# First chunk ahead of the weight splits, and the reciprocal deviation one slot earlier

**Profile.** How to read it: one execution, slowest core, us unless ns; L and a number is a source line. 1 busy time by engine, 2 the same in 40 slices (tenths; PEclk the granted TensorE clock), 3 DMA queues, 4 the chain that set the end, 5 groups by cost and what they waited for, 6 DMA issues and landing times.

```text
span 2145.9 us, 44877 instructions
## 1 busy us (share of the span) xinstructions
PE 2025.3 (94%) x10800; PEld 1449.4 (68%) x10800; DVE 1644.6 (77%) x3338; ACT 1198.5 (56%) x1737; POOL 925.6 (43%) x904
## 2 busy tenths in 40 slices
PE   2999998999999999999999999998999999999999
PEld 2777777666666577777777777775333347777777
DVE  3777777777777667767758888886677788888887
ACT  3666664555555656666645444444667664454443
POOL 1655555232333356666644444442212234444444
PEclk9999999999999999999999999999999999999999
DMA  4333335223332134344411111112433411111111
GB/s 162 107 104 110 105 103 149 70 80 102 95 98 85 45 112 122 112 117 119 121 40 42 40 49 49 39 45 91 130 106 99 127 36 40 45 44 44 39 49 69
DMA packets 119981, 179.34 MB, mean 84 GB/s; under 512 B 33408, under 2 KB 37856, under 8 KB 119776
## 3 DMA queue, kind: packets, MB, share of 16 engines
q1 hardware_dynamic: 119904, 178.41, 27.5%
HBM read 147.15 MB, written 31.20 MB: 83 GB/s over the span
## 4 chain that ended last, share of the span: by engine, by line
PE 58%; issue 15%; POOL 13%; DVE 9%; ACT 2%; DMA 1%; POOLq 1%; DVEq 1%; SPq 1%; ACTq 0%
PE pair L389 12%; PE pair L391 12%; PE pair L390 11%; POOL h_lo L1305 9%; PE bank L611 4%; PE pair L697 3%; PE pair L719 3%; PE bank L589 2%; PE pair L780 2%; PE bank L389 2%; POOL rstd L1230 1%; DVE rmax L1134 1%; PE bank L391 1%; PE bank L390 1%; PE pair L706 1%
## 5 line engine op out<-in xcount | busy, mean ns | idle before, releaser
L1311 POOL TENSOR_TENSOR h_lo<-hid,h_hi 128x512 fp32r<-128x512 f32 x256 | 333.7, 1304 | 428.4 <-ACT h_hi L873 428.3
L389 PE MATMUL pair<-xnT_hi,w_hi 128*128 (+1 forms) x1056 | 433.2, 410 | 0.8 <-DVE prod L1057 0.8
L1305 POOL TENSOR_TENSOR h_lo<-hid,h_hi 128x512 fp32r<-128x512 f32 x256 | 329.8, 1292 | 228.6 <-ACT h_hi L841 227.3
L391 PE MATMUL pair<-xnT_hi,w_lo 128*128 (+1 forms) x1056 | 418.5, 396 | 0.0
L390 PE MATMUL pair<-xnT_lo,w_hi 128*128 (+1 forms) x1056 | 416.6, 395 | 0.0
L868 ACT ACTIVATE hid<-pair,bias 128x512 f32<-128x512 f32 x256 | 176.5, 689 | 328.1 <-PE pair L391 315.5
L389 PE MATMUL pair<-h_hi,w_hi 128*128 128x512 f32 x784 | 317.9, 405 | 19.1 <-POOL h_lo L1305 9.6
L391 PE MATMUL pair<-h_hi,w_lo 128*128 128x512 f32 x784 | 309.5, 395 | 0.0
L390 PE MATMUL pair<-h_lo,w_hi 128*128 128x512 f32 x784 | 308.2, 393 | 0.0
L1077 DVE TENSOR_SCALAR h_hi<-pair,nb 128x512 fp32r<-128x512 f32 x256 | 191.2, 747 | 83.6 <-PE pair L391 82.7
L1057 DVE SCALAR_TENSOR_TENSOR prod<-pair,bias,wb 128x512 f32<-128x512 f32 x256 | 191.0, 746 | 68.4 <-PE pair L391 55.7
(11 more groups left out here) (164 smaller groups left out, 3246.4 us busy)
## 6 DMA issues: line engine op xcount, KB each, us to landing
wb<-parts_dram SPq DMA_DIRECT2D x512, 128.0 KB, 2.8
wb<-parts_dram SPq DMA_DIRECT2D x128, 256.0 KB, 3.3
parts_dram<-attn_parts SPq DMA_DIRECT2D x96, 256.0 KB, 3.0
attn_q_st<-parts_dram SPq DMA_DIRECT2D x64, 256.0 KB, 2.7
k_one<-parts_dram SPq DMA_DIRECT2D x128, 64.0 KB, 2.4
attn_k_st<-parts_dram SPq DMA_DIRECT2D x32, 256.0 KB, 3.0
stage_w<-in_w_dram SPq DMA_DIRECT2D x32, 130.0 KB, 2.5
stage_w<-in_w_dram SPq DMA_DIRECT2D x6, 512.0 KB, 8.7
```

Of the source, the lines that this page charges most:

```text
L389: eng.matmul(o, w_hi_, v_hi, start=start, stop=False, **kw)
L391: return eng.matmul(o, w_lo_, v_hi, start=False, stop=stop, **kw)
L1305: eng.tensor_tensor(h_lo[:, p % NH0, :], hid[:, unit_of(p) % NHID, :] if p else hs[:, :], h_hi[:, p % NH0, :].bitcast(F32), ALU.subtract). ...
L1311: eng.tensor_tensor(h_lo[:, j % NH1, :], hid[:, j // 2 % NHID, :], h_hi[:, j % NH1, :].bitcast(F32), ALU.subtract).then_inc(lo1p_ready, 1)
```

**Timings so far.**

| what | value |
|---|---|
| median of 3 runs | 2148.38 us |
| the profiled execution's own time | 2147.88 us |
| its span | 2145.9 us |
| TensorE (PE) busy | 2025.3 us, 94% |
| VectorE (DVE) busy | 1644.6 us, 77% |
| ScalarE (ACT) busy | 1198.5 us, 56% |
| GpSimd (POOL) busy | 925.6 us, 43% |
| PE busy in 125.20 to 166.70 us, about one ffn0 chunk | 40.22 of 41.50 us |
| DVE busy in 42.00 to 84.00 us, about the first chunk | 30.19 of 42.00 us |
| a 256 KB transfer, issue to landing | 2.7 to 3.0 us |
| POOL idle ahead of h_lo of slot 1 in one chunk (210.71 us) | 1.21 us |
| POOL rstd in that chunk (211.95 us) | 1.01 us |

**Task.**

```
x = x + 0.5 * ffn0(layernorm(x))      # 32 experts, top 8 by sigmoid, one shared expert, gate * up, down
x = x + attn0(layernorm(x))           # causal softmax, 16 heads of 8
x = x + 0.5 * ffn0(layernorm(x))
x = x + 0.5 * ffn1(layernorm(x))      # 8 experts, top 2, relu
x = x + attn1(layernorm(x))           # relu attention with a norm of its own
x = x + 0.5 * ffn1(layernorm(x))

layernorm(x) = (x - mean) / sqrt(var + 1e-5)
ffn0: logits = x @ Wr + br;  w = top8(sigmoid(logits)) / (sum + 1e-9)
      shared = silu(x @ Wg_s + bg_s) * (x @ Wu_s + bu_s) @ Wd_s + bd_s
      routed = sum_e w_e * (silu(x @ Wg_e + bg_e) * (x @ Wu_e + bu_e) @ Wd_e + bd_e)
```

**Change tried.** The queue of transfers now begins with the first chunk's quarter megabyte of x, the constants and the weight piece that holds the router, and the rest of x and of the pieces follow. The first four splits stand between the prep steps of the first chunk, the other four in its slots 1 to 8. TensorE, ScalarE, VectorE and GpSimd wait for single pieces instead of for everything. The staging buffers move in SBUF, and GpSimd clears `k_one` from its other end. Apart from that, the reciprocal deviation (`rstd`) of the next chunk is made in slot 1 instead of slot 2 of each ffn0 chunk that does not follow attn0 directly.

```diff
 PREP = {
-    "ffn0": ((0, 1, 2, 3, 4, 6, 6, 7), (8, 8, 9, 9, 10, 11, 12, 12, 13, 15, 15)),
+    "ffn0": ((0, 1, 1, 3, 4, 6, 6, 7), (8, 8, 9, 9, 10, 11, 12, 12, 13, 15, 15)),
...
+LOAD_ORDER = (6, 2, 4, 0, 1, 3, 5, 7)
+LOADS_FIRST = {"act": {"hi": (0,), "lgT": (1,), "wT_out": (2, 3)}, "dve": {"lo": (0,), "top_a": (1,), "end": (2, 3)}}
+LOADS_LATER = {"act": {1: 4, 3: 5, 5: 6, 7: 7}, "dve": {2: 4, 4: 5, 6: 6, 8: 7}}
...
             for _, engine, step in prep_table("ffn0", STAGES[0]):
                 if engine == who:
+                    for n in LOADS_FIRST.get(who, {}).get(step, ()):
+                        cut_hi(eng, n) if who == "act" else cut_lo(eng, n)
                     prep(eng, step, Chunk(0, 0))
+            if begin is not None:
+                begin()
...
+        def loaded(blocks):
+
+            return w_lo_done, max(LOAD_ORDER.index(b * P // LOAD) for b in blocks) + 1
+
+        def cut_hi(eng, n):
+
+            _, hi, _, cols = loads[n]
+            eng.wait_ge(w_in[n % 4], 16 * (n // 4 + 1) + (16 * QUAD if n == len(loads) - 1 else 0))
+            eng.activation(hi, stage_w[:, n % 4, 0:cols], ACT.Copy).then_inc(w_hi_done, 1)
+
+        def cut_lo(eng, n):
+
+            _, hi, lo, cols = loads[n]
+            eng.wait_ge(w_hi_done, n + 1)
+            eng.tensor_tensor(lo, stage_w[:, n % 4, 0:cols], hi.bitcast(F32), ALU.subtract).then_inc(w_lo_done, 1)
...
         def pe_ffn0(eng, ch, p):
             base = ROUND + ch.g * NPS
             eng.wait_ge(hid_ready, base + reader(p, NGATE, NPS))
+            if ch.very_first:
+                eng.wait_ge(*loaded([GATE0 + unit_of(p), UP0 + unit_of(p)]))
...
                 if ch.s == 0 and ch.first and p < H:
-                    eng.memset(mem0.k_one[:, p // QUAD, p % QUAD, :].bitcast(F32), 0.0).then_inc(k_zeroed, 1)
+                    if p == H // 2:
+                        eng.wait_ge(w_lo_done, len(loads))
+                        eng.wait_ge(bd_lo_done, 1)
+                        eng.wait_ge(row_in, 16)
+                    i = H - 1 - p
+                    eng.memset(mem0.k_one[:, i // QUAD, i % QUAD, :].bitcast(F32), 0.0).then_inc(k_zeroed, 1)
...
-            eng.dma_start(x[:, :, :], x_in).then_inc(x_in_sem, 16)
-            eng.dma_start(stage_c[:, :], consts[:, 0:C_SEL0]).then_inc(small_in, 16)
...
+            eng.dma_start(x[:, 0:NT, :], x_in[:, 0:NT, :]).then_inc(x_in_sem, 16)
+            eng.dma_start(stage_c[:, :], consts[:, 0:C_SEL0]).then_inc(consts_in, 16)
+            load(0)
+            eng.dma_start(bias[:, :], biases).then_inc(bias_in, 16)
+            for n in range(1, 4):
+                load(n)
+            eng.dma_start(stage_bd[:, :], bd3).then_inc(bd_in, 16)
+            eng.wait_ge(x_in_sem, 16)
+            eng.dma_start(x[:, NT:NB * NT, :], x_in[:, NT:NB * NT, :]).then_inc(x_in_sem, 16)
+            load(4)
+            load(5)
             store_weights(eng, Chunk(0, 0))
             for i in range(NWB):
                 spread(eng, Chunk(0, 0), i)
+            load(6)
+            load(7)
+            eng.dma_start(row[:, :, :], rows).then_inc(row_in, 16)
...
             def begin():
 
                 for n in LOADS_FIRST["dve"]["end"]:
                     cut_lo(eng, n)
                 eng.wait_ge(bd_hi_done, 1)
...
                 if ch.kind == "ffn0":
+                    if ch.very_first and slot in LOADS_LATER["dve"]:
+                        cut_lo(eng, LOADS_LATER["dve"][slot])
                     dve_ffn0(eng, ch, slot)
...
-            eng.wait_ge(const_ready, 2 + E1 + 1)
-            eng.wait_ge(bd_lo_done, 1)
+            eng.wait_ge(const_ready, 2 + E1)
```

More of the change, by code:

```diff
@@ L240, in build @@
         with ExitStack() as part:
-            mem0 = AttnMemory("attn0", sb, part)
-        w1_hi, w1_lo = sb("w1_hi", [P, NW1, P], F32R), sb("w1_lo", [P, NW1, P], F32R)
-        with ExitStack() as part:
             stage_w = sb("stage_w", [P, 4, LOAD], F32, part)
@@ L248, in build @@
             stage_bd = sb("stage_bd", [96, D], F32, part)
+        with ExitStack() as part:
+            mem0 = AttnMemory("attn0", sb, part)
+        w1_hi, w1_lo = sb("w1_hi", [P, NW1, P], F32R), sb("w1_lo", [P, NW1, P], F32R)
         with ExitStack() as part:
@@ L271, in build @@
         neg = cbf[:, C_NEG:C_NEG + P]
-        x_in_sem, small_in = sem("x_in_sem"), sem("small_in")
+        x_in_sem, consts_in, bias_in, bd_in, row_in = map(sem, ("x_in_sem", "consts_in", "bias_in", "bd_in", "row_in"))
         w_in = [sem(f"w_in{i}") for i in range(4)]
@@ L321, in build @@
                 loads.append((src[:, a:b], hif[:, a:b], lof[:, a:b], b - a))
+        loads = [loads[i] for i in LOAD_ORDER]
         areas = scratch.rearrange("g i h r s -> (g i h r s)").bitcast(F32).rearrange(
@@ L410, in prep_table, with run @@
             return put + steps
-        def run(eng, who, prep, tail_, main, between=None):
+        def run(eng, who, prep, tail_, main, between=None, begin=None):
             def body(s, c):
@@ L518, in pe_prep @@
                 eng.wait_ge(xnT_lo_ready, ch.G + 1)
+                if ch.very_first:
+                    eng.wait_ge(*loaded([WR0]))
                 if ch.s == FIRST1 and ch.first:
@@ L537, in pe_prep @@
             if step == "q":
+                if ch.first and ch.ga == 0:
+                    eng.wait_ge(w_lo_done, len(loads))
                 eng.wait_ge(xnT_lo_ready, ch.G + 1)
@@ L556, in down0 @@
                 eng.wait_ge(yT_ready, ch.g)
+            if ch.very_first:
+                eng.wait_ge(*loaded([DOWN0 + unit_of(p)]))
+                eng.wait_ge(bd_lo_done, 1)
             ins = products(eng, bank[5][:, :], w0_hi[:, DOWN0 + unit_of(p), :], w0_lo[:, DOWN0 + unit_of(p), :],
@@ L796, in act_prep @@
                 eng.wait_ge(lgT_ps, ch.gf + 1)
+                if ch.very_first:
+                    eng.wait_ge(bias_in, 16)
                 eng.wait_ge(w_out, 16 * ch.gf)
@@ L911, in dve_prep @@
                     eng.wait_ge(x_done, ONE + ch.G - NB + 1)
+                elif ch.very_first:
+                    eng.wait_ge(x_in_sem, 16)
+                elif ch.before().first:
+                    eng.wait_ge(x_in_sem, 32)
                 for t in range(NT):
@@ L1071, in dve_ffn1 @@
                 if j == 1 and ch.s == FIRST1 and ch.first:
+                    eng.wait_ge(const_ready, 2 + E1 + 1)
                     eng.wait_ge(h_used, ROUND + ch.gf * NPS)
@@ L1441, in _, with load @@
         def _(eng):
-            eng.dma_start(x[:, :, :], x_in).then_inc(x_in_sem, 16)
-            eng.dma_start(stage_c[:, :], consts[:, 0:C_SEL0]).then_inc(small_in, 16)
[L1444 to L1450, removed]
+            def load(n):
+                src, _, _, cols = loads[n]
                 if n >= 4:
@@ L1462, in _ @@
                 spread(eng, Chunk(0, 0), i)
+            load(6)
+            load(7)
+            eng.dma_start(row[:, :, :], rows).then_inc(row_in, 16)
+            eng.wait_ge(zeroed, 2)
+            for i, src in enumerate((mixed_sb, mem0.aT)):
+                eng.dma_start(stacks[i, :, NROW * HD:PC, :], src[:, :]).then_inc(scr_w, 16)
             for s in range(len(STAGES)):
@@ L1490, in _, with begin @@
                 eng.sem_inc(counts, ROUND)
-            eng.wait_ge(small_in, 64)
+            eng.wait_ge(consts_in, 16)
             eng.activation(ident_r[:, :], stage_c[:, C_ID:C_ID + P], ACT.Copy).then_inc(const_ready, 1)
             eng.activation(cbf[:, :], stage_c[:, :], ACT.Copy).then_inc(const_ready, 1)
[L1494 to L1499, removed]
+            def begin():
+                eng.wait_ge(bd_in, 16)
+                eng.wait_ge(w_lo_done, 1)
+                eng.activation(w0_hi[bd_rows, DOWN0 + NP, :], stage_bd[bd_rows, :], ACT.Copy).then_inc(bd_hi_done, 1)
             def main(eng, ch, slot):
                 if ch.kind == "ffn0":
+                    if ch.very_first and slot in LOADS_LATER["act"]:
+                        cut_hi(eng, LOADS_LATER["act"][slot])
                     act_ffn0(eng, ch, slot)
@@ L1509, in main @@
                     act_attn0(eng, ch, slot)
-            run(eng, "act", act_prep, act_tail, main)
+            run(eng, "act", act_prep, act_tail, main, begin=begin)
         @block.vector
@@ L1518, in _, with begin @@
                 eng.sem_inc(counts, ROUND)
-            eng.wait_ge(small_in, 64)
             for e in range(E1):
                 eng.memset(iota8[:, :, e], float(e)).then_inc(const_ready, 1)
[L1522 to L1530, removed]
+            def begin():
+                for n in LOADS_FIRST["dve"]["end"]:
+                    cut_lo(eng, n)
+                eng.wait_ge(bd_hi_done, 1)
+                eng.tensor_tensor(w0_lo[bd_rows, DOWN0 + NP, :], stage_bd[bd_rows, :], w0_hi[bd_rows, DOWN0 + NP, :].bitcast(F32),
+                                  ALU.subtract).then_inc(bd_lo_done, 1)
+                eng.wait_ge(bias_in, 16)
```

(3 more changed lines are left out.)

**Predicted.** TensorE was taken to bound the kernel once it runs, with its gate matmuls starting late. From 2148.4 us, the start took 20.5 and the deviation 12, giving 2115.9, predicted as 2116 us, range 2109 to 2127.

**Outcome.** New time over old: 0.9842, so faster.

The changed kernel takes 2114.86 us (median of 4 runs, 2110.93 to 2118.45) against 2148.01 us before (2147.45 to 2151.19). That is 33.2 us less, a ratio of 0.9842 with a 95% interval of 0.982 to 0.9865. The forecast was 2116 us.

A forecast was written before the change was run, and what follows sets the result against it.

The forecast's parts named there:

- the start: Kernel start up to the first gate matmuls and first chunk: -23.7 + 0.7 + 2.5 = -20.5 us.
- the deviation: ffn0 chunks: power in GpSimd's slot 1 gap, VectorE reaches xnT_lo sooner; some 13 chunks with 0.9 us each, -12 us.
- The start's head start: Before the first chunk's norm: it starts near 4 us instead of 27.69, 23.7 us earlier; path to the gates stays.
- The third subtraction: Between routing weights and first gate: adds about 1.2 us of VectorE, of which some 0.7 shows.
- What the first chunk gives back: Slots 2 to 8: four moved subtractions, 4.9 us of VectorE, three ahead of xnT_lo; 2.5 us reach TensorE.
- The way to the other side: Late transfers (10 us) and splits (10) eat the head start, power delays 15 down products by 1 us: near 2153 us.

The follow-up runs named there:

- the queue freed: Changed kernel with the load of row and the two writes of zeros and ones issued before the routing weights are stored, not after the weight loads; 2114.04 us.

**Why the prediction was right, and where its terms were off.**

The forecast was 2116 us (2109 to 2127) and the kernel takes 2114.86 us, 33.2 us less than before. It was right that TensorE bounds the kernel and that two separate things each took standing time from it. Of the terms, the start was forecast at 20.5 us and gave 18.1 when changed alone, the deviation at 12 and gave 16.3. Both steps had the right cause and the wrong size, the errors went opposite ways, and so the total came within about 1 us of the forecast in part by luck.

**The main cause is two parts of about equal size.** With the start changed alone the kernel took 2129.66 us (18.1 us less), with the reciprocal deviation moved alone 2131.47 us (16.3 us less). The start lets TensorE begin its gate products 23.0 us earlier, and the deviation takes away the 1.1 us that TensorE waited in each of 13 ffn0 chunks for a product's input (`xnT_lo`). Leads below are how many us earlier a trace reaches the same copy of ScalarE than the trace of the kernel before.

**The start's head start, forecast 23.7 less 0.7 us: right.** The first chunk's x was used 3.3 us after its issue at 0.82 (3.0 forecast), the norm began at 4.11 instead of 27.69, and the first gate product at 18.76 instead of 41.80, 23.0 us earlier. The third subtraction showed with 0.5 us on that path, where 0.7 was forecast.

**What the first chunk gives back, forecast 2.5 us: too small, and one of its causes was missed.** The forecast took it all from the weight subtractions moved into the chunk's slots. They did reach TensorE through xnT_lo (VectorE's low part of the next chunk's transposed norm), with a wait of 2.19 us; with the queue freed it was 2.09, and with one subtraction placed behind xnT_lo as well 0.64. Left out of the sum was the transfer queue. Weight loads, a load called `row` and two writes stand ahead of the fifth spread of routing weights in the one queue that SyncE issues; VectorE waited 2.55 us for it and TensorE 1.67 us in turn. With `row` and the two writes issued earlier this wait fell to short ones of 0.3 us at most. Waits of 1.67 + 2.19 = 3.9 us stand against the forecast 2.5; in all, the changed kernel's lead over the kernel before fell from 23.6 to 19.0 us in that chunk, 4.6 us where 0.7 + 2.5 were forecast. With the start changed alone it fell from 23.8 to 17.6 us; TensorE's clock was granted at 0.59 from 42 to 46 us in that trace and at 1.00 in the changed kernel's. The fifth spread was issued at 31.96 us, right behind the three transfers that were moved. The Trainium skill, in "DMA: Bandwidth & Descriptors", section "Anatomy of one DMA — SWDGE (gpsimd) path", says that any semaphore wait happens on the issuing sequencer before dispatch. That section is on transfers issued by GpSimd, and these are issued by SyncE; the trace agrees for them as far as it shows SyncE standing 5.8 us in two waits for VectorE's subtractions (w_lo) ahead of weight loads of its own, and then issuing in the program's order.

**The deviation, forecast 12 us: the mechanism was right, its size too small.** Made one slot earlier, it was to let VectorE reach xnT_lo sooner, for which TensorE waited in each chunk. The power takes 1.01 us and fits in GpSimd's gap in slot 1. TensorE's waits for xnT_lo in the whole run fell from 15.5 us in 14 waits to 1.4 us in one with this move alone. The forecast took 0.9 us for 13 chunks. A chunk, from one start of ScalarE's copy `hs` to the next, went from 40.22 to 39.04 us, 1.2 us shorter at the same work. Over the two ffn0 stages the lead grew by 8.2 and 9.3 us, 17.5 in all. Of the 1.2 us of that chunk 1.05 are idle time of TensorE (1.35 us before, 0.30 after) and the rest is busy time, so a chunk won a little more than the 1.1 us of the wait, and the forecast had taken only 0.9 of it.

**Not all of the deviation's cost was that one hand-over.** With the logits one slot later and the deviation left where it was, the kernel took 2135.09 us, 11.7 us less: TensorE waited for xnT_lo only once, 1.4 us, although VectorE idled as before. Of the remaining 4.6 us, 4.0 stand as waits for GpSimd's `h_lo` (13.6 us in 15 waits against 9.6 in 9); the rest is within the spread of the runs. When the router's last step also moved one slot closer to its reader, TensorE waited 19.5 us for it and only 6.6 us were won. The earlier deviation takes the delay away at its source: with it TensorE's waits for `h_lo` stayed at 9.6 us in 9.

**Between the stages some of the lead went, and why stays open.** Against the one trace of the kernel before, the lead fell from 26.5 to 22.9 us around the second ffn0 stage's begin, and it fell by 3.5 to 3.6 us there with either half of the change alone too. In the two kernels in which only steps of the router had moved it did not fall by more than 0.4 us. The granted clock goes with it: from 680 to 780 us it was 0.97 in the kernel before and in those two, and 0.91 in every kernel that had a half of the change. The forecast had no such term. Whether the change brings the lower clock or the place of the waits in a run does is not shown. Where ffn1 begins it fell by 2.4 us in the changed kernel and in the one with the deviation alone, and not at all with the start alone. Granted clocks of 0.51 to 0.8 stand in single stretches of 7 us or so there.

The way to the other side, in which late transfers and moved subtractions eat the head start, did happen, but with 3.9 us and not 20; and the power cost the down products nothing that shows: TensorE's waits for `h_lo` were 8.9 us in 9, against 9.6 in 9 before.

**What to carry to other kernels.**

Do not let a kernel prepare all its weights before the first tile: load the first tile and the piece its first step needs, and put the other splits into the waits of that step's own chain. Then look for what now shares a queue with the first tile's transfers. And when an engine that isn't the bottleneck idles at the head of a stretch in which it then works without a pause, the idle time is paid at the stretch's end by whoever waits there: moving the late input cost nothing that showed here, since its engine had a gap, and moving only the reader handed a part of the wait to the next one.

**What the runs showed of the hardware.**

A short wait of TensorE can cost more than its length. Three kernels have nearly the same wait for xnT_lo in the first chunk (2.19 us in the changed kernel, 2.18 with the start changed alone, 2.09 with the transfer queue freed). From 34 to 42 us TensorE had stood 3.86, 3.62 and 2.08 us of 8. The granted clock stayed at 1.00 in the first, fell to 0.59 from 42 to 46 us in the second, and to 0.75 and 0.83 from 38 to 46 us in the third, which had stood least. At those numbers the engine spent part of the stretch at its lower level, 1.2 of 2.4 GHz; its 128x512 matmuls took 0.63 us there in the second and third, and 0.39 to 0.40 in the first. The Trainium skill, in "TensorE: Matmul & The Clock Gate", section "Part 1: The HAM clock gate", says that a gate sets the clock by how busy the engine has been recently; the traces agree only in that each fall came with a wait, and show that the amount of waiting alone does not decide it.

A granted clock of 1.00 in the profile does not vouch for the first matmuls of a run. The gate products begin with matmuls of 0.63 to 0.78 us, 11 in a row in the kernel before (41.80 to 46.22 us) and 9 in the changed one (18.76 to 22.31 us), 4 to 11 in the eight traces, before they take 0.39 to 0.40 us; the profile gives 1.00 for these stretches too.

Where the stages change, a trace of the changed kernel has TensorE 6.36 of 7 us busy at a granted clock of 0.51, right after it had been 5.80 of 7 busy at full clock (bounds, us, busy us and count of PE, PEld, DVE, ACT and POOL, granted clock, share and GB/s of the transfers):

```profile
709.00:716.00 7.00, 5.80 (x52) 3.72 (x44) 1.38 (x2) 4.33 (x6) 2.08 (x4) 1.00 0.39 117
716.00:723.00 7.00, 6.36 (x38) 3.01 (x39) 0.65 (x1) 2.89 (x3) 1.27 (x2) 0.51 0.01 2
```

The changed kernel's four runs spread over 7.5 us (2110.93 to 2118.45), at mean granted clocks of 0.982 and 0.979 for the fastest and the slowest. With all steps of the router up to its transposes one slot later, the six runs of one kernel fell into two groups, 2137.3 to 2139.1 us at 0.986 or 0.987 and 2143.3 to 2145.7 us at 0.983. A gain of one or two us in one chunk, as freeing the queue or placing one subtraction later may bring, can be read in a trace but not in the median.
